# Six expert blocks per chunk at steps 1, 3, 6, 8, 12, 14, and the second z projection one step later

**Trace summary.** The page is one execution under the profiler, slowest core; times in us unless marked ns, Lnnn a source line. Parts: engine busy times, 40 slices in busy tenths (PEclk is TensorE's granted clock), DMA queues, the critical chain, the costliest instruction groups (busy, mean ns, idle before and its releaser), DMA issues.

```text
span 1381.6 us, 21125 instructions
## 1 busy us (share of the span) xinstructions
PE 1175.9 (85%) x6308; PEld 1006.6 (73%) x6308; DVE 1165.6 (84%) x1346; ACT 1029.6 (75%) x2061; POOL 1135.6 (82%) x1097
## 2 busy tenths in 40 slices
PE   5695746489999999989999999989999999979877
PEld 2484635378888887878888787878888787867765
DVE  5458978689898889899898989898898989889995
ACT  1443635478898888988898988989897988866653
POOL 2333887789898999989898999999998999967875
PEclk9877978789999999999999999999999999989988
DMA  9653522744636374544636363645546473634643
GB/s 311 238 239 139 181 85 89 257 147 147 222 115 229 97 234 128 179 160 150 214 112 229 116 232 113 202 140 184 178 132 222 125 231 95 206 123 140 201 124 90
DMA packets 105550, 233.29 MB, mean 169 GB/s; under 512 B 14944, under 2 KB 62560, under 8 KB 103136
## 3 DMA queue, kind: packets, MB, share of 16 engines
q1 hardware_dynamic: 94000, 211.37, 46.9%
q0 software_dynamic: 6144, 16.79, 3.7%
q10 hardware_dynamic: 5296, 3.79, 0.9%
HBM read 190.75 MB, written 41.16 MB: 168 GB/s over the span
## 4 chain that ended last, share of the span: by engine, by line
PE 39%; DVE 31%; ACT 12%; issue 7%; POOL 6%; DMA 3%; ACTq 1%; SPq 0%; DVEq 0%; POOLq 0%
DVE hs L1067 17%; PE m L1273 14%; PE m L1285 7%; DVE prod L1087 5%; PE ysum L1229 5%; ACT hs L775 4%; PE pj L1182 3%; DVE dx L1016 3%; POOL rows_d L524 3%; ACT L863 3%; PE pj L1193 2%; PE pj L1201 2%; PE pj L1172 2%; ACTq L639 1%; DVE u L1032 1%
## 5 line engine op out<-in xcount | busy, mean ns | idle before, releaser
L563 POOL TENSOR_TENSOR u<-dx,bc 128x1024 f32<-128x1024 f32 (+1 forms) x240 | 547.9, 2283 | 104.3 <-DVE hs L1067 70.4
L1067 DVE TENSOR_TENSOR_SCAN hs<-hs,u 128x1024 f32<-128x1024 f32 x240 | 549.8, 2291 | 96.3 <-ACT hs L775 69.3
L775 ACT ACTIVATE hs<-delta,a_neg 128x256 f32<-128x256 f32 x1024 | 425.7, 465 | 126.6 <-DVE prod L1087 124.5
L1087 DVE TENSOR_TENSOR prod<-hs,bc 128x1024 f32<-128x1024 f32 x256 | 311.3, 1216 | 5.6 <-DMA bc<-bc_d 4.9
L1273 PEld LDWEIGHTS m<-xsT,w1s 128*128 128x128 f32 x2304 | 269.1, 193 | 11.4 <-ACT xsT L736 6.9
L1273 PE MATMUL m<-xsT,w1s 128*128 128x128 f32 x2304 | 273.2, 277 | 1.1
L1285 PE MATMUL m<-w2s,hT 128*128 x1152 | 261.4, 380 | 0.0
L589 POOL TENSOR_TENSOR half<-prod 128x512 f32<-128x512 f32 x196 | 250.6, 1278 | 0.0
L1285 PEld LDWEIGHTS m<-w2s,hT 128*128 128x128 f32 x1152 | 216.9, 191 | 28.4
L1229 PE MATMUL ysum<-prod,ident 128*128 128x256 f32 x480 | 133.6, 430 | 65.0 <-DVE gz L1009 55.4
L1229 PEld LDWEIGHTS ysum<-prod,ident 128*128 128x128 f32 x480 | 103.4, 219 | 87.9 <-issue 59.8
(11 more groups left out here) (137 smaller groups left out, 1386.8 us busy)
## 6 DMA issues: line engine op xcount, KB each, us to landing
w1s<-w SPq DMA_DIRECT2D x147, 512.0 KB, 4.7
bc<-bc_d SPq DMA_DIRECT2D x128, 512.0 KB, 5.7
rows_d<-w1s SPq DMA_DIRECT2D x10, 1024.0 KB, 13.2
xs<-rows_d SPq DMA_DIRECT2D x74, 128.0 KB, 2.6
yrows_d<-xs SPq DMA_DIRECT2D x72, 128.0 KB, 4.5
w2s<-w SPq DMA_DIRECT2D x8, 1024.0 KB, 8.0
w2s<-x SPq DMA_DIRECT2D x8, 512.0 KB, 12.7
xnT_d<-w2s SPq DMA_DIRECT2D x16, 256.0 KB, 6.0
```

Of the source, the lines that this page charges most:

```text
L563: ins = nc.gpsimd.tensor_tensor(u_buf(g, kk)[:, 0:states * T].rearrange("p (s t) -> p s t", s=states), dx[:, ci, c, :].unsqueeze(1).broadc ...
L775: ins = nc.scalar.activation(hs[:, kk % 2, s * T:(s + 1) * T], delta[:, ci, c, :], ACT.Exp, scale=a_neg[:, c, SQ * q + s:SQ * q + s + 1])
L1067: nc.vector.tensor_tensor_scan(hs[:, kk % 2, :], hs[:, kk % 2, :], u_buf(g, kk), 0.0, ALU.mult, ALU.add).then_inc(scan_done, 1)
L1087: nc.vector.tensor_tensor(prod[:, kk % 2, :], hs[:, kk % 2, :], bc[:, 1, SQ * q:SQ * q + SQ, :].rearrange("p s t -> p (s t)"), ALU.mult).t ...
```

**Starting point.**

- median of 3 runs: 1379.52 us (1379.24 to 1382.85)
- profiled execution: 1383.38 us, its span 1381.6 us
- share of the span busy: PE 85%, DVE 84%, POOL 82%, ACT 75%
- busy in 629 to 714 us (85.00 us): PE 79.59, POOL 79.28, ACT 75.58, DVE 75.12 us; granted clock 1.00
- one block on ScalarE: two gelus of 597 ns mean, two table loads of 1283 ns
- block matmuls: 3.73 us for the first 32, 3.62 us for the other 16 (at 650.66 and 656.61 us)

**Task.**

```python
xn = layernorm(x)
x_in, z = split(xn @ in_proj_w.T)            # 512 | 512
x_in = silu(causal_conv4(x_in) + conv_b)
delta_in, Bp, Cp = split(x_in @ x_proj_w.T)
delta = softplus(delta_in @ dt_proj_w.T + dt_proj_b)
def step(h, inp):                             # scan over 4096 tokens
    dA = exp(dt[:, :, None] * A[None])
    h = dA * h + dt[:, :, None] * bt[:, None, :] * xt[:, :, None]
    return h, einsum('bds,bs->bd', h, ct) + D * xt
mamba = (y * silu(z)) @ out_proj_w.T
h = gelu(einsum('bnd,edf->benf', xn, w1))     # F = 1024
moe = einsum('bne,bend->bnd', comb, einsum('benf,efd->bend', h, w2))
out = x + mamba + moe
```

**Modification.** Of the six blocks per chunk the third to the sixth move: from steps 7, 10, 13, 15 to 6, 8, 12, 14, in both chunks of a group. The second z projection moves from step 13 to 14 and its copy from 14 to 15; the load of xnT, tied to `Z_AT[1] + 1`, moves from step 14 to 15. No instruction is added or removed.

```diff
-CHUNK_EVEN = (1, 3, 7, 10, 13, 15)
-CHUNK_ODD = (17, 19, 23, 26, 28, 30)
+CHUNK_EVEN = (1, 3, 6, 8, 12, 14)
+CHUNK_ODD = (17, 19, 22, 24, 28, 30)
...
-Z_AT = (12, 13)
-Z_COPY_AT = (13, 14)
+Z_AT = (12, 14)
+Z_COPY_AT = (13, 15)
```

**Estimate beforehand.** All four engines were taken as nearly full, with losses in local queues. Per chunk 3.5 us of waits go, less 1.3 at step 6 and 1.0 for xnT: 1.2 us, 14 us over 12 chunks, so 1366 us, range 1346 to 1392.

**Effect.** The kernel now needs 12.3% more time.

The changed kernel takes 1553.26 us (median of 4 runs, 1541.58 to 1558.81), the kernel before 1379.87 us on the same chip; the ratio is 1.1232, with a 95% interval of 1.1194 to 1.1271. That is 173 us more, with the same instructions.

What follows compares the result with a forecast made beforehand.

Steps and rivals of the forecast that it cites:

- the load's issue to come one step later: xnT load: leaves about 5 to 6 us later, 6.5 to 7 us of room, about 1 us of new wait per chunk.
- the x projections come without a block's matmuls: TensorE at the next chunk's start: enters the x projections without 3.6 us of block matmuls before them.
- sentence on the other side: xnT load late in most chunks, holding up TensorE and ScalarE: 3 us lost per chunk, 2 won, 1392 us; slower 0.29.
- two heavy ScalarE steps side by side: Block at 6 after the step with both silus and their table loads: a new wait of 1 to 1.5 us.
- parting the delta projection from the block at 7: Delta projections at 7 and 10 no longer share a step with a block's first half; no size given.
- ScalarE's waits inside the gelus: ScalarE's gelus: their waits, 51.4 us, stay as they are.
- the gain: VectorE's scan waits for ScalarE's exponentials at steps 13 to 15: of 4.3 us per chunk perhaps 3.5 go.
- The work is unchanged: Whole kernel: the change adds no work, it only spreads the steps.
- the strongest risk: xnT load landing late in most chunks, at its longest 14.7 us, holding up the first x projection; 1392 us.

**Why the prediction was wrong.**

**The main cause.** The change makes the kernel 173 us slower in two ways. The larger, shown with one edit: the load of the next chunk's tokens (xnT) moved from step 14 to 15, where it is issued behind SyncE's wait for a row store to land, a wait that belongs to the block at step 14. With that load alone put ahead of the wait, all else as in the change, the kernel took 1444.20 us against 1553.26 us: 109 us of the 173. The rest is mostly the block at step 8: with the load put ahead and that block back at step 10 the kernel took 1401.22 us, 43 us less (some 50 us by the ratios to the kernel before on each chip, 1.0468 and 1.0108). The 15.7 us by which that kernel is still behind (1401.22 against 1385.53 us on its chip) are not traced to one cause.

**The step that failed for the load.** The prediction took the load's issue to come one step later, about 5 to 6 us, with 6.5 to 7 us of room left before its use by TensorE's x projection, and charged 1 us per chunk. It looked at the load's input and its landing (median 7.6 us) and not at what stands ahead of it in SyncE's program at its new place. In the changed kernel the z projection ended at 731.35 us, a row store had been issued at 730.20 us, the row load that waits for its landing left at 734.71 us and the tokens' load at 736.04 us; TensorE then stood 8.52 us. The room was wrong too: TensorE would have been at the x projection 4.1 us after the z projection. The prediction counted it as a gain that the x projections come without a block's matmuls (3.6 us) before them; these matmuls had been part of the load's room. With the second z projection, its copy and the load moved alone, the chunks with a block at 15 keep them: the load has 8.45 us there, and no wait follows. By two comparisons a held-back load costs 9.1 us of time: 109.1 us for 12 of them put right, and 54.9 us for the six that the later z projection makes by itself (1435.28 us). The prediction's sentence on the other side did name this load, with 3 us a chunk and 1392 us, but for a slow landing and not for a wait ahead of its issue; it was mis-sized by a factor of three.

**What a late load sets off.** TensorE's idle time isn't all. In the 8.40 us up to 743.9 us it does nothing, and in the 5.10 us after that it works at a lower clock. The changed kernel, in windows (us; busy us and count of PE, PEld, DVE, ACT and POOL; granted clock; DMA share; GB/s):

```profile
735.50:743.90 8.40, 0.00 (x0) 0.00 (x0) 4.89 (x6) 2.10 (x6) 8.40 (x9) 0.62 0.76 247
743.90:749.00 5.10, 5.02 (x21) 4.31 (x22) 2.25 (x4) 1.85 (x2) 1.06 (x2) 0.63 0.03 9
```

The granted clock of 0.63 is a mean between the two levels, 2.4 and 1.2 GHz; the first x projection takes 2.07 us there and 1.04 us in the kernel before. The Trainium skill, TensorE: Matmul & The Clock Gate, Part 1: The HAM clock gate, says that the throttled state is the default and that activity releases it; these rows agree, 0.63 after an idle stretch and 1.00 in 713 to 735 us, where TensorE is busy for 19.54 of 22.00 us. The convolution's taps, which need this projection, stand in VectorE's program ahead of the scan, which so loses 6.23 us.

**The step that failed at 5 to 9.** The prediction saw two heavy ScalarE steps side by side, the silus at 5 and the block at 6, and charged 1 to 1.5 us there. That place was the wrong one. The block at 6 cost nothing measurable by itself: moved back to 7, with 8 already back, 1396.71 us against 1401.22 us, ratios 1.0103 and 1.0108. The cost is at step 8, which the prediction never priced: a block there puts its gelus on ScalarE ahead of the first softplus, and its matmuls on TensorE behind the delta projection, so the gelu waited 3.61 us, and VectorE's finish_delta, which takes the softplus's last function, the Ln, waited 8.69 us in each chunk, where it waited 0.64 us before. It even called parting the delta projection from the block at 7 a relief. It took ScalarE's waits inside the gelus to stay as they are; over the span they went from 64.0 to 123.5 us. With the softplus moved ahead of the gelus the time fell only to 1525.75 us: VectorE then waits for the exponentials in place of the Ln (75.3 us from 400 us on, against 22.7 us). The block is in the wrong stretch, not only in the wrong order.

**The step that failed for the gain.** The prediction put the gain at 3.5 us of 4.3 us of waits for ScalarE's exponentials, read at the end of one even chunk, and took it for all 12. In the odd chunks the last two blocks were at 12 and 14 already, which the diff shows. The wait for the exponentials did fall, from 69.3 us over the span to 35.8 us, but in no run did the kernel become faster than before. With both blocks at 7 and 10, the load put ahead, and only the ends of the chunks as changed, it was 47.7 us, 21.6 us less than before; the wait for the taps rose by 21.8 us in the same run (52.3 against 30.5 us), and that kernel is 1.0% slower than before. But there TensorE still waits 28.5 us for the load in the chunks, against 1.0 us before, so what the spread of the late blocks to 12 and 14 is worth with a load in time stays open. That the later z projection can be worth something shows in another pair: with all blocks as changed, the second z projection and its copy at the later steps and the load ahead of the wait took 1444.20 us, with all three at their old steps 1479.02 us, and the exponentials' wait was 34.4 against 57.5 us.

**What was right.** The work is unchanged (VectorE busy 1167.5 against 1165.6 us), the waits for the exponentials shrink, and the late load is the strongest risk. Its size decides.

**What to carry to other kernels.**

Before moving an issue in a queue that runs in program order, list the waits that stand ahead of its new place, not only those of its own operands: a 5 us move became a 9 us loss with a neighbour's wait. Work taken away from in front of a transfer's user is also the transfer's room. Before moving a block of work, ask of each engine which small operation of the serial chain (here pj: projection, softplus, finish) now comes behind it; idle time that looks free on one engine is the slack of that chain. Read a periodic schedule in every kind of period before multiplying a wait by their number.

**What the runs showed of the hardware that was not expected.**

- The landing time of the same 259 KB load differs with the schedule: medians over the 15 loads were 7.6 us before, 6.3 us after the change and 4.2 us when it was issued ahead of two 512 KB broadcasts; the least was 3.2 us in all three.
- In the changed kernel TensorE waited 3.68 us for the softplus chain and the delta projection behind it, at 707.08 us, took 5.23 us, against 3.62 us in the kernel before; the granted clock of 707 to 712.5 us was 0.71. In the four other chunks of 600 to 1000 us it was 3.69 us and 5.41 us.
- Waits don't add: 87 us less waiting for the Ln was worth 43 to 50 us of time. The two halves of the change cost 98.6 and 54.9 us alone (153.5 us) and 173 us together. The moved even blocks bring the block at 14, which holds the load back, into six more chunks; the blocks' 98.6 us and twelve held-back loads at 9.1 us would make 208 us, and the 34.8 us by which the later z projection helps beside the new block steps bring it back to 173 us. These are differences of the same runs and no further test.
